# Column-normalisation roots on ScalarE and VectorE, dummy products up to the first transposes, base product behind these

### Which function is being tuned?

```python
def _ln_c(v, eps=1e-06):                      # over the 64 channels of each pixel
    m = jnp.mean(v, axis=1, keepdims=True)
    s = jnp.var(v, axis=1, keepdims=True)
    return (v - m) / jnp.sqrt(s + eps)

x = x + _L0_conv_ref(_ln_c(x), w_off, b_off, w_dcn)   # x: (4, 64, 16, 16) f32
t = _to_tokens(x)
t = t + _L0_ffn_ref(_ln_t(t), Wg, bg, W1, b1, W2, b2) # 8 experts, hidden 256, top 2, erf GELU
x = _from_tokens(t, x)
```

### What was edited?

The root of half b is made in three steps: ScalarE takes the square root of variance plus epsilon (rt), VectorE its reciprocal (rstd) and then nb as before. VectorE's separate addition of epsilon is gone. On VectorE stats1 moves behind xn0.0, on ScalarE xpl0 behind rt1 and xn1.1, and bevac0 behind xpl0. TensorE makes ten dummy products ahead of the first transposes and one behind the base product, which comes behind the transposes. ScalarE's first instruction is a Sqrt instead of a Gelu, and a Gelu on one column (gel0) stands ahead of xs0.

```diff
-WARM = 9
+WARM = 10
 PE_ORDER = (
-    "baseM0 xnT0 early4 conv0 xnT1 PJ0.1 RA0 RM0 conv1 ...
+    "xnT0 baseM0 early1 conv0 xnT1 PJ0.1 RA0 RM0 conv1 ...
 ACT_ORDER = (
-    "bevac0 xn0.1 xpl0 xn1.1 xk0.0 xk0.1 xk1.0 xpl1 pj0.1 ay1 ay0 tm0 ... ex0.0 pj2.1 xs0 ...
+    "rt0 xn0.1 rt1 xn1.1 xpl0 bevac0 xk0.0 xk0.1 xk1.0 xpl1 pj0.1 ay1 ay0 tm0 ... ex0.0 pj2.1 gel0 xs0 ...
 DVE_ORDER = (
-    "kz0 kzero0 kbase0 stats0 stats1 nb0 xn0.0 kint0 nb1 xpu0 xn1.0 kpick0 om0 ...
+    "kz0 kzero0 kbase0 stats0 rstd0 nb0 xn0.0 stats1 rstd1 kint0 nb1 xpu0 xn1.0 kpick0 om0 ...
 POOL_ORDER = (
-    "rstd0 rstd1 rstdt0 rstdt1 ya0.1 ya0.2 ya0.3 ya1.1 ya1.2 "
+    "rstdt0 rstdt1 ya0.1 ya0.2 ya0.3 ya1.1 ya1.2 "
...
-        ve1 = sb("ve1", [P, NB * NT])
+        eps = sb("eps", [P, 1])
+        root1 = sb("root1", [P, NB * NT])
...
+            pool.memset(eps[:, :], LN_C_EPS).then_inc(pool_const, 1)
             pool.memset(power[:, :], -0.5).then_inc(pool_const, 1)
...
-                if kind == "rstd":
-                    here = slice(2 * NT * n[0], 2 * NT * (n[0] + 1))
-                    pool.wait_ge(pool_const, 3)
-                    rstd(var1, upto(f"stats{n[0]}"), ve1[:, here], rs1[:, here], rstd1)
-                elif kind == "rstdt":
+                if kind == "rstdt":
...
             act.wait_ge(pool_const, 3)
-            act.activation(tanh_d[:, 0:1], power[:, 0:1], ACT.Gelu).then_inc(act_chain, 1)
+            act.activation(tanh_d[:, 0:1], eps[:, 0:1], ACT.Sqrt).then_inc(act_chain, 1)
...
+                if kind == "rt":
+                    here = slice(2 * NT * b, 2 * NT * (b + 1))
+                    act.wait_ge(var1, upto(f"stats{b}"))
+                    act.activation(root1[:, here], mv1[:, here, 1], ACT.Sqrt, bias=eps[:, :]).then_inc(root1_ready, 1)
+                elif kind == "gel":
+
+                    act.wait_ge(pool_const, 4)
+                    act.wait_ge(act_chain, 1)
+                    act.activation(tanh_d[:, 0:1], power[:, 0:1], ACT.Gelu).then_inc(act_chain, 1)
...
                     last = dve.bn_aggr(mv1[:, t, :], st1[:, t, :])
-                chained(last)
-                a, z = tiles[0], tiles[-1] + 1
-                dve.tensor_scalar(ve1[:, a:z], mv1[:, a:z, 1], LN_C_EPS, None, ALU.add).then_inc(var1, 1)
+                last.then_inc(var1, 1)
...
+                elif kind == "rstd":
+                    here = slice(2 * NT * b, 2 * NT * (b + 1))
+                    dve.wait_ge(root1_ready, upto(f"rt{b}"))
+                    dve.reciprocal(rs1[:, here], root1[:, here]).then_inc(rstd1, 1)
```

More of the change, by code:

```diff
@@ L264, in metaformer_kernel @@
                              "xpad_zeroed"))
-        var1, rstd1, nb1_ready, xn1T, xpad_low, xpad_high = (sem(n) for n in ("var1", "rstd1", "nb1_ready", "xn1T", "xpad_low", "xpad_high"))
+        var1, root1_ready, rstd1, nb1_ready, xn1T, xpad_low, xpad_high = (sem(n) for n in ("var1", "root1_ready", "rstd1", "nb1_ready", "xn1T", "xpad_low", "xpad_high"))
         xn1_saved = dict(ACT=sem("xn1_act"), DVE=sem("xn1_dve"))
@@ L400, in _ @@
                 kind, n = kind_of(step), numbers(step)
-                if kind == "rstd":
-                    here = slice(2 * NT * n[0], 2 * NT * (n[0] + 1))
-                    pool.wait_ge(pool_const, 3)
-                    rstd(var1, upto(f"stats{n[0]}"), ve1[:, here], rs1[:, here], rstd1)
-                elif kind == "rstdt":
+                if kind == "rstdt":
                     here = slice(2 * n[0], 2 * n[0] + 2)
+                    pool.wait_ge(pool_const, 4)
                     rstd(var2, upto(f"st{n[0]}"), ve2[:, here, :].rearrange("p i j -> p (i j)"), rs2[:, here, :].rearrange("p i j -> p (i j)"), rstd2)
@@ L466, in _ @@
                 b = n[0]
-                if kind == "foldc":
+                if kind == "rt":
[6 more added lines that the diff above has]
+                    act.activation(tanh_d[:, 0:1], power[:, 0:1], ACT.Gelu).then_inc(act_chain, 1)
+                elif kind == "foldc":
                     act.wait_ge(pool_const, 2)
```

### Where does the old version spend its time?

How to read it: one execution, slowest core, us unless ns; L and a number is a source line. 1 busy time by engine, 2 the same in 40 slices (tenths; PEclk the granted TensorE clock), 3 DMA queues, 4 the chain that set the end, 5 groups by cost and what they waited for, 6 DMA issues and landing times.

```text
span 85.8 us, 1633 instructions
## 1 busy us (share of the span) xinstructions
PE 75.7 (88%) x544; PEld 39.5 (46%) x544; DVE 55.9 (65%) x166; ACT 43.1 (50%) x77; POOL 12.4 (14%) x18
## 2 busy tenths in 40 slices
PE   3977997997785999898789999999999999999970
PEld 3957663753341556455345444433335254333540
DVE  5897958879489687996876895234966730024560
ACT  4226399998884700002002894932325979947000
POOL 4071000000000000000800000004029050001720
PEclk9999999999999999999999999999999999999999
DMA  1639700002559999999999980089000000990003
GB/s 19 211 84 319 292 0 8 4 0 69 145 199 289 257 287 258 266 262 275 262 265 263 264 223 14 8 243 229 17 0 0 0 17 2 224 245 21 0 0 122
DMA packets 7815, 12.14 MB, mean 142 GB/s; under 512 B 1584, under 2 KB 3696, under 8 KB 7808
## 3 DMA queue, kind: packets, MB, share of 16 engines
q1 hardware_dynamic: 7664, 11.95, 51.9%
q10 hardware_dynamic: 144, 0.10, 0.3%
HBM read 11.16 MB, written 0.88 MB: 140 GB/s over the span
## 4 chain that ended last, share of the span: by engine, by line
PE 52%; DMA 11%; SPq 9%; DVE 6%; issue 6%; ACT 5%; POOL 4%; POOLq 2%; ACTq 0%
PE banks L958 17%; PE banks L969 13%; DMA spread_hats<-hat_rows 8%; PE banks L803 6%; PE banks L918 6%; SPq L325 5%; DMA hat_rows<-hlast 3%; SPq L322 3%; POOL rs L388 2%; PE banks L844 2%; DVE xn L750 2%; POOLq L152 2%; SPq L310 2%; POOL ya L419 2%; PE banks L932 1%
## 5 line engine op out<-in xcount | busy, mean ns | idle before, releaser
L550 ACT ACTIVATE at<-banks,b_col 128x512 f32<-128x512 f32 x32 | 19.5, 689 | 7.3 <-PE banks L969 4.3
L958 PE MATMUL banks<-x2s,w_sb 64*128 64x512 f32 x64 | 15.3, 607 | 0.0
L969 PE MATMUL banks<-at,w_sb 128*64 128x512 f32 (+1 forms) x72 | 14.6, 549 | 0.0
L342 DVE TENSOR_TENSOR spread_hats<-spread_hats 128x1024 f32<-128x1024 f32 (+1 forms) x10 | 11.1, 1115 | 2.6 <-DMA spread_hats<-hat_rows 2.5
L388 POOL TENSOR_TENSOR rs<-ve,power 128x4 f32<-128x4 f32 x4 | 5.0, 1239 | 53.4 <-DVE ve L585 50.3
L729 DVE TENSOR_TENSOR at<-banks,x_hats 128x1024 f32<-128x1024 f32 x8 | 9.5, 1220 | 2.6 <-PE banks L813 1.5
L499 ACT ACTIVATE proj<-banks 128x512 f32<-128x512 f32 (+1 forms) x8 | 5.2, 649 | 10.1 <-PE banks L874 9.9
L765 DVE SCALAR_TENSOR_TENSOR x_hats<-banks,b_col,row_hl 128x512 f32<-128x512 f32 (+1 forms) x5 | 3.2, 644 | 9.9 <-DMA row_hl<-gate_rows 7.3
L918 PE MATMUL banks<-spread_hats,proj 128*64 128x256 f32 x72 | 8.9, 386 | 0.6 <-DVE spread_hats L342 0.6
L969 PEld LDWEIGHTS banks<-at,w_sb 128*64 128x64 f32 x72 | 4.9, 136 | 9.0 <-issue 6.1
L918 PE MATMUL banks<-at,proj 128*64 128x256 f32 x72 | 8.4, 383 | 0.4 <-DVE at L729 0.4
(11 more groups left out here) (103 smaller groups left out, 83.0 us busy)
## 6 DMA issues: line engine op xcount, KB each, us to landing
spread_hats<-hat_rows SPq DMA_DIRECT2D x24, 256.0 KB, 6.8
w_sb<-in_w SPq DMA_DIRECT2D x2, 512.0 KB, 3.8
at<-gate_rows SPq DMA_DIRECT2D x4, 256.0 KB, 4.6
row_hl<-gate_rows SPq DMA_DIRECT2D x4, 256.0 KB, 4.7
spread_hats<-hat_rows SPq DMA_DIRECT2D x6, 128.0 KB, 5.3
hat_rows<-hrow SPq DMA_DIRECT2D x4, 128.0 KB
wdcn<-in_w_dcn SPq DMA_DIRECT2D x1, 288.0 KB, 3.3
xt<-in_x_tok SPq DMA_DIRECT2D x2, 128.0 KB, 2.5
```

Source lines behind the costliest of these rows:

```text
L342: engine.tensor_tensor(spread_hats[:, i, 1:, k0:k0 + m, :], spread_hats[:, i, 1:, k0:k0 + m, :], spread_hats[:, i, 0, k0:k0 + m, :].unsque ...
L550: act.activation(hid[:, m % H_RING, half, c, :], two_banks(f"H{h}.{j}.{c}")[:, half * 512:(half + 1) * 512], ACT.Gelu, bias=b1_col[:, col: ...
L958: last = pe.matmul(two_banks(step)[:, half * 512:(half + 1) * 512], w1_sb[rows_, j, c * P:(c + 1) * P], x2s[rows_, 2 * h:2 * h + 2, :], st ...
L969: last = pe.matmul(part(bank(step)[O * half:O * half + O, :]), w2_sb[:, j + PAIRS * half, c, :], part(hid[:, (PAIRS * h + j) % H_RING, hal ...
```

### What were the times without the change?

| | |
|---|---|
| Three runs, us | 89.02, 86.74, 88.78; median 88.78 |
| Profiled execution | 87.55 us, its span 85.8 us |
| Busy in the span | PE 75.7 us (88%), DVE 55.9 (65%), ACT 43.1 (50%), POOL 12.4 (14%) |
| Granted TensorE clock | 1.0 over the span |
| The four statistics of half 1 on VectorE | L566 0.60 us and L569 0.38 us |
| Integer constants kint (L646, L648) on VectorE | 6.55 to 7.03 us |
| ACTIVATE on 128x4 (L537) | 205 ns |
| Longest idle time of ScalarE | 9.25 us, before its copy (L499) at 38.79 |
| Last piece of the chain in the front part | ACT hrow L504 to 17.61, then DVE, the row writes, and their reads, the last of which lands at 37.3 |

### What did the forecast say?

The prediction took the path through the first 17 us, by way of the first convolution and a ScalarE chain releasing row writes and DMA reads, to set the end: 88.8 + 0.6 = 89.4 us, range 87.5 to 91.2.

### What happened to the run time?

The kernel now needs 2.4% more time.

The changed kernel takes 90.32 us (median of 10 runs, 88.93 to 91.98), the kernel before, in the same runs, 88.36 us (86.74 to 89.13). The ratio is 1.0244, with a 95% interval of 1.0165 to 1.0323. Every ratio in this document leaves out the executions more than 1.5% above the fastest of their kernel, so it is not the quotient of the medians beside it. The kernel is slower; as the interval lies on both sides of 2%, whether by more or by less than 2% is not settled.

What follows compares the result with a forecast made beforehand.

Steps and rivals of the forecast that it cites:

- likeliest case: Whole kernel: the first convolution 0.6 us later gives 89.4 us, within 2% of the kernel before; chance 0.55.
- the first transposes start near 5.9 instead of 6.95 us: Front of the kernel: root on ScalarE and reciprocal on VectorE let TensorE's first transposes start 1.0 us earlier.
- the 0.21 assumed: Front, ScalarE: time in us for the square root, taken from the small ScalarE row of the profile.
- this is not kept: Front: second-half steps delay ScalarE's padding copy, so the 1.0 us is lost and the first convolution starts 0.6 us later.
- what moves the first convolution moves the end: First 17 us: the path setting the end runs through the first convolution, so its 0.6 us delay reaches the end.
- the Gelu load at gel0 falls into idle time: ScalarE near 39 us: the Gelu table load falls into its idle time; nothing is added to the sum.
- no table load ahead of Tanh: ScalarE chain holding back the row writes: the 89.4 us sum includes no 1.28 us load before the first Tanh.
- The term of 1.3 us: ScalarE chain before the first Tanh: Sqrt's table lacks Tanh, a 1.28 us load, about 90.7 us; held for one in three.

### Why the prediction held in its range and missed in its likeliest case

The forecast was 89.4 us in a range of 87.5 to 91.2; measured were 90.32 us. The main cause of the 2% is a second table load on ScalarE. With Sqrt as its first function ScalarE holds a table without Tanh, so a load of 1.28 us (13.90 to 15.18 us) comes before the first Tanh, which needed none in the kernel before, in the chain that releases the row writes and the DMA reads. With that load moved into idle time of ScalarE (the one-column Gelu that stood at 42 us was put at 10 us), and nothing else changed, the kernel took 88.08 us beside 87.88 us of the kernel before (ratio 1.0011, 0.9955 to 1.0067). With that load alone put into the kernel before, it took 88.71 us beside 87.88 us (ratio 1.0143, 1.0094 to 1.0192).

The Trainium skill, "ScalarE: Activation LUTs", section "Table sets: the hidden batching unit", lists Sqrt and Gelu as anchors of different sets and names Tanh beside Exp and beside Sigmoid; its rule is to batch activations by set. The trace agrees that Sqrt's table does not serve Tanh, and the table loaded for Tanh did not serve Gelu, as a third load stands ahead of Gelu at 42.24. That Gelu's table serves Tanh is shown by the kernel before, which has a single load. The Trainium skill, "ScalarE: Activation LUTs", section "What ACT_TABLE_LOAD costs", gives about 1283 ns for the load and 1380 ns for a drain beside it. The load is 1.28 us here, but Tanh starts 0.01 us after it and the load comes right behind the Abs ahead of it; the load alone, put into the kernel before, delayed TensorE's second projection by 1.4 to 1.5 us. The measurement decides: a switch costs 1.3 to 1.5 us here, not 2.66.

Point by point:

- Predicted: the first transposes start near 5.9 instead of 6.95 us. Measured 6.06. Right; the root on ScalarE takes 0.30 us instead of the 0.21 assumed, and the reciprocal 0.18. The Trainium skill, "ScalarE: Activation LUTs", section "What ACT_TABLE_LOAD costs", puts each per-partition pointer operand at about 93 ns; the root has one, the 205 ns row that it was sized by has none, and the 0.30 us agree with it.
- Predicted: this is not kept, since the second half's statistics, root and xn1.1 stand ahead of the padding copy, which moves the first convolution from 8.47 to 9.05 us. Measured 8.98. Right: with the padding copies put first (and the early table load kept) the first convolution started at 8.20. What it is worth at the end is less sure than predicted (0.6 us). With the table load out of the way the chain's first addition to the residual (xr0) came 0.47 us later than before, and the span of the one profiled execution was 0.5 us longer, of which about 0.1 us is the moved load, not quite hidden. The timed executions put the loss at 0.1 us, between a gain of 0.4 and a loss of 0.6.
- Predicted: what moves the first convolution moves the end. This was so in the changed kernel, and fails where ScalarE behind it is late. With the padding copies first and the table load still early, the first convolution started 0.27 us earlier than in the kernel before, and xr0 still came 0.47 us later (ratio 1.0068, 1.0023 to 1.0114). There the load stood in ScalarE's path: it began at 10.27, and a copy whose input was ready at 10.29 started at 11.79. No run has that order without the load.
- Predicted: the Gelu load at gel0 falls into idle time. Right: it ran from 42.24 to 43.52, with 3.83 us of waiting left on ScalarE behind it. But this load was counted as the only new one; two were.
- Predicted as the likeliest case: no table load ahead of Tanh, 89.4 us, within 2%. This step failed: the load came, at 13.90. It was priced (1.28 us, 90.7 us in all) and held for one in three. The median was 90.32 us. The term of 1.3 us belonged in the sum. Three executions at clock 1.0 took 88.93 to 89.41 us, near the 89.4 of the likeliest case, but with the load in them. That nearness is luck, and so is in part that of the median to 90.7: the forecast starts from 88.8 us, where the kernel before took 88.36 us in the same runs, and it has no fall of the clock in it.
- Not foreseen: the granted clock falls in most executions of the changed kernel, to 0.978 to 0.981 in seven of thirteen and to 0.962 in three. In the profiled one it was 0.50 to 0.51 from 17.5 to 20.75 us. Against the same kernel profiled again without a fall, ScalarE's first step on the second half's rows (ay3) started 1.3 us later and the end came 0.9 us later. The kernel before had 0.995 or more in each of the 32 executions run beside the experiments.

The sum, read after the fact without the fall of the clock: the changed kernel run again had a span of 87.5 us where the kernel before had 85.8, 1.7 us more. The load alone made 1.1 us of span, the rest of the change with the load out of the way 0.5 us. Together 1.6 us. These are spans of single executions. The ratios say the same more roughly: 1.0143 for the load alone, 1.0011 for the rest, 1.0193 (1.0136 to 1.025) for the kernel run again. The fall of the clock adds 0.9 to 1.1 us where it comes once. Its cause stays open. A wait of TensorE of 2.14 us behind the load is not enough: the kernel before with that load had the same wait and kept 0.997 or more in ten of ten executions. Filling that wait left 0.97 in one of four, filling the wait ahead of the first convolution left 0.981 and 0.962 in two of four, and with no load ahead of Tanh at all 0.98 still came in two of ten. All kernels in which it fell to 0.981 or lower have the new order at the front, with the first transposes near 6 us. But the kernel with the padding copies first has that too, and kept 0.995 or more in ten of ten; the front order alone in the kernel before was not tried.

### What carries over to other kernels?

Before a new function goes to ScalarE, list the functions it computes in order of time and mark where the table must change; every mark that stands in the chain of waits costs a load. The cure is a dummy activation of the next table's function in an idle stretch ahead of it, placed by the timeline; here moving one instruction brought the ratio from 1.0193 or 1.0244 down to 1.0011, which is 1.6 to 2 us. The idle stretch must be as long as the load and the dummy together: where the load of 1.28 us stood directly ahead of a copy whose input was ready at 10.29, that copy started at 11.79. And a gain at one step is only kept if the next in-order steps on the engine that follows do not stand between it and what waits: the first transposes came 0.9 us earlier and the first convolution 0.5 us later.

### What did the runs show of the hardware?

- Gelu's table serves Tanh, Abs, Copy and Identity; Sqrt's serves Abs, Copy and Identity but not Tanh (a load of 1.28 us at 13.90). The table that was loaded for Tanh behind Sqrt did not serve Gelu (another load of 1.28 us at 42.24).
- The root of 128x4 values takes 1.06 us on GpSimd; ScalarE and VectorE together need 0.51 us from the start of the root (4.43) to the end of the reciprocal (4.94), the handover between the engines included.
- The same kernel with the same waits kept clock 1.0 in some executions and fell in others, in the profiled one to 0.50 or 0.51 from 17.5 to 20.75 us, behind a wait of TensorE of 2.14 us; the eight products that pick the second half's rows then took 1.71 us in place of 0.89.
- The wait of VectorE for one of the reads of the row buffer varied from 0.21 to 1.11 us between kernels whose reads were issued in the same order. And the kernel before had spans from 84.8 to 87.9 us in 25 executions, all at clock 0.995 or more. So one trace tells starts in the front part well, and differences of the whole span under some 3 us poorly; for these the ratios over many executions are needed.
